# A decoder layer on one core: jobs of the next batch put in other slots of TensorE's order, context turned two batches ahead

## The chip, the cores and the metric

The kernel runs on one core of a Trainium2 chip. The metric is the device time of one execution in microseconds (us). The engines are named as in the profile: PE is TensorE, DVE VectorE, ACT ScalarE, POOL GpSimd and SP the engine that issues most DMAs.

## The reference, cut to what matters

The layer has three parts, each followed by a residual sum and a layer norm: a wavelet mixing of the input, a cross attention of 256 queries to 1601 keys in each of 16 batches, and a mixture of 15 experts. The change is in the cross attention:

```python
def _L0_xattn_ref(query, key_in, value, group_prob, mask, wq_k, wq_b, ...):
    # NUM_HEADS = 16, HIDDEN = 128; query [16, 256, 128], key_in = value = ctx [16, 1601, 128]
    q = _split_heads(query @ wq_k + wq_b, H)
    k = _split_heads(key_in @ wk_k + wk_b, H)
    v = _split_heads(value @ wv_k + wv_b, H)
    logits = jnp.einsum('bhqd,bhkd->bhqk', q, k) / jnp.sqrt(jnp.asarray(dh, q.dtype))
    neg = (1.0 - mask.astype(q.dtype)) * -1000000000.0
    logits = logits + neg[:, None, :, :]
    attn = jax.nn.softmax(logits, axis=-1)
    attn = attn * group_prob[:, None, :, :]
    out = jnp.einsum('bhqk,bhkd->bhqd', attn, v)
    out = out.transpose(0, 2, 1, 3).reshape(query.shape[0], -1, H * dh)
    return out @ wo_k + wo_b
```

`mask` and `group_prob` (here the gate) are [16, 256, 1601] and come from memory for each batch.

## The kernel before

The first function, `cross_pass`, holds the wavelet part as a prologue in eight chunks and then the attention; `experts_pass` follows with the experts. All engines have their programs written out by hand, and semaphores alone tie them together. Nothing is scheduled by a planner: the order of each engine is the order of the code, and two tables, `front_jobs` and `side_jobs`, say at which slot a job is done.

A batch has 4 groups (g) of 4 heads, and a group has 13 slots (t), one for each tile of 128 keys. So a batch has 52 slots, named (g, t) here, and the 16 batches follow one another. In slot (g, t) TensorE does, in this order (`outline`):

- the scores of tile t (L1063, into `ps_s`), for which the exponentials of the slot before must be done;
- a step of the sweep (L1047): query times keys for a later group, to find the largest score of each row. A step fills a pair of banks of `ps_r`, and VectorE reduces it (L802). Slots 0 to 5 of a group do steps 8 to 15 of the next group, slots 6 to 12 steps 0 to 7 of the group after the next; so the first group of the next batch begins in (2, 6). Slots 1, 4 and 10 do two steps ("double slots");
- the job that stands in `front_jobs` for the slot, then the one in `side_jobs`;
- the apply (L1080): values times weights of the tile four slots back (LAG = 4), summed up in `ps_o`. In slot 4 it starts a new group and must wait until ScalarE has copied the last group's sums (`copy_sums`, L668) to `o_sb`;
- the second step of a double slot.

ScalarE takes the exponential (L752, two per slot), copies the results of front jobs out of their bank (`copy_job`), turns the mask into a large negative number (`fill`, L657) and puts two tiles of the gate into PSUM for VectorE (`show_gate`, L678, after slots 1 and 7). GpSimd multiplies nine of a group's 13 tiles by the gate (L573), VectorE the four in `DVE_TILES` one slot later (L1017).

The jobs prepare the next batch. For a front job ScalarE empties the bank, for a side job VectorE:

- ctx0 to ctx3 (L1125) transpose the context, 128 keys a transpose, into `ctx_T`; k0 to k3 (L1130) and v0 to v3 (L1139) make keys and values of it; x1 (L1128) and q (L1136) make the queries; f0 to f6 (L1121) transpose the gate;
- k and q are then split into three bf16 parts in turns of GpSimd (`rest_k`, `split_k`, L545 and L552; `rest_q`, `split_q`) and ScalarE (`cut_k`, `cut_q`, L651 and L646);
- count, total and row (L1149) find the keys that are masked for all queries; top (L1151) transposes a group's row maxima; sum (L1154), turn and out finish a group and the batch before.

SP's queue places the parts of k and q and the maxima into the operand buffers, 14 DMAs for q, 16 for each group of k with the two of row (L410, L416, L423, L469), in the order of the function `cycle` under `block.sync`.

`ps_r` has four banks. Which bank a step or job takes is worked out before the program is built: a job takes the bank that has been held longest, a step the pair (0, 1) or (2, 3) whose later holder is the older one, and `wait_free` waits for the reader of what was there:

```python
            if turn[0] == "m":
                lo = min((0, 2), key=lambda k: (max(since[k:k + 2]), since[k] + since[k + 1]))
                banks_of[turn] = [lo, lo + 1]
            else:
                banks_of[turn] = [min(range(4), key=lambda k: since[k])]
            freed_at[turn] = sorted({holder[k][1] for k in banks_of[turn] if holder[k]})
```

The prologue runs the first batch's jobs and steps between the wavelet chunks, by the table `CHUNK_JOBS`.

Of the kernel before, what the change touches and what calls it, by code (L numbers as in the profile page):

```python
# [72 lines left out]
class CrossShapes:  # L73
# [7 lines left out]
    SHOW = (1, 7)  # L81
# [48 lines left out]
def cross_pass(nc, x, W_qkv, b_qkv, W_out, b_out, weight_q, weight_v, ctx, gate, mask, wq, bq, wk, bk, wv, bv, wo, bo, x1_dram, y2_dram):  # L130
# [34 lines left out]
    with Scope(nc, "x") as s:  # L165
# [141 lines left out]
        fronts = [front_jobs(b == 0, b == B - 1) for b in range(B)]  # L307
# [85 lines left out]
        def _(sp):  # L393
# [86 lines left out]
            def prologue():  # L480
                sp.wait_ge(made, 6)
                place_ones()
                load_x1_q(0)
# [11 lines left out]
                load_ctx(1)  # L495
# [26 lines left out]
        def _(pool):  # L522
# [44 lines left out]
            def cycle(b, u, is_first, is_last):  # L567
                number = front_number[b]
                for g, t, n in walk(b):
# [24 lines left out]
        def _(act):  # L594
# [147 lines left out]
            def cycle(b, u, is_first, is_last):  # L742
                front, side = front_number[b], side_number[b]
                for g, t, n in walk(b):
# [966 lines left out]
```

## Time and profile before

| | us |
|---|---|
| median of 3 runs | 2192.81 (2189.29 to 2195.22) |
| the profiled execution, its own time | 2190.65 |
| its span, first to last instruction | 2189.0 |
| busy in the span: PE, DVE, ACT, POOL | 2010.7, 1727.3, 1392.0, 1500.6 |
| one batch (window of batch 8) | 107.90 |
| granted TensorE clock, mean | 0.966 |

The page of the profile gives each engine's busy time as a share of the span. The span has the prologue up to 161 us, the 16 batches up to some 1875 us, and the expert pass. A share over the whole span mixes these. So the windows view of a single batch is the better guide to the part that the change touches, and the list of waits, taken over whole batches, says what the idle time of an engine was for. In that list a row of PEld is the weight load, which may stand idle while matmuls run; a row of PE is time in which no matmul ran.

### The profile page before, as it was taken

Reading aid. Unit: us, or ns where it says so; the run is one execution under the profiler, and the core shown is the slowest. Engines: PE = TensorE matmul, PEld = TensorE weight load, DVE = VectorE, ACT = ScalarE, POOL = GpSimd, SP = SyncE. Lnnn points to the kernel's source line nnn. Section 1 sums busy time; section 2 is a strip of 40 time slices with the busy share of each in tenths; the row PEclk is TensorE's granted clock in tenths of the full one; section 3 lists DMA queues with packets and bytes.
Section 4 is the critical chain, followed back from the end, with each engine's and each line's share of the span. In section 5 each row is a group of like instructions: output and inputs, shape, how many; then the busy total and the mean of one; then the engine's idle time right before and its main releaser. Section 6 shows DMA issues by size and latency. Waiting matters only on the chain. (4 is left out here: it accounts for less than half of the span.)

```text
span 2189.0 us, 44024 instructions
## 1 busy us (share of the span) xinstructions
PE 2010.7 (92%) x15930; PEld 791.0 (36%) x15930; DVE 1727.3 (79%) x3041; ACT 1392.0 (64%) x2573; POOL 1500.6 (69%) x712
## 2 busy tenths in 40 slices
PE   6899999999999999999999999999999999599998
PEld 4532323233323233333332323233323232276766
DVE  5857878787888787878888878888878887388876
ACT  2307676767676767676767676767777767344443
POOL 0108888888888888888889888888888989300000
PEclk7859999999999999999999999999999999799999
DMA  3312322323232323222223232323232210200000
GB/s 97 102 39 76 78 81 70 85 66 90 63 91 65 89 73 80 76 79 74 77 72 80 69 82 68 82 67 83 67 85 64 69 33 7 58 16 19 11 10 10
DMA packets 112370, 142.33 MB, mean 65 GB/s; under 512 B 19102, under 2 KB 89072, under 8 KB 112160
## 3 DMA queue, kind: packets, MB, share of 16 engines
q1 hardware_dynamic: 81242, 74.75, 14.3%
q10 hardware_dynamic: 30278, 62.73, 9.8%
q8 instruction: 127, 2.08, 0.4%
q0 software_dynamic: 640, 2.10, 0.2%
q14 instruction: 83, 0.68, 0.1%
HBM read 76.75 MB, written 6.29 MB: 38 GB/s over the span
## 5 line engine op out<-in xcount | busy, mean ns | idle before, releaser
L573 POOL TENSOR_TENSOR x_weights<-x_weights,x_gate_T 128x1024 f32<-128x1024 f32 x576 | 1350.6, 2370 | 319.4 <-ACT x_weights L752 318.7
L802 DVE TENSOR_REDUCE x_top<-x_ps_r 128x2 f32<-128x800 f32 (+1 forms) x1024 | 994.4, 988 | 295.4 <-PE x_ps_r L1047 284.5
L752 ACT ACTIVATE x_weights<-x_ps_s 128x512 f32<-128x512 f32 x1664 | 903.7, 596 | 428.6 <-PE x_ps_s L1063 419.9
L1080 PE MATMUL x_ps_o<-x_weights,x_values 128*32 128x512 f32 x6656 | 886.6, 605 | 22.1 <-ACT x_o_sb L668 21.8
L1047 PE MATMUL x_ps_r<-x_k_aug,x_q_aug 57*128 57x400 bf16 (+1 forms) x2048 | 362.0, 338 | 4.0 <-DMA x_k_aug<-x_row_bf 2.5
L1063 PE MATMUL x_ps_s<-x_q_aug,x_k_aug 60*128 60x256 bf16 x3328 | 326.0, 274 | 23.4 <-ACT x_weights L752 9.7
L1063 PEld LDWEIGHTS x_ps_s<-x_q_aug,x_k_aug 60*128 60x128 bf16 x3328 | 110.4, 95 | 592.0 <-ACT x_weights L752 421.5
L1017 DVE TENSOR_TENSOR x_weights<-x_weights,x_ps_g 128x1024 f32<-128x1024 f32 x256 | 309.9, 1210 | 16.6 <-ACT x_weights L752 16.6
L1080 PEld LDWEIGHTS x_ps_o<-x_weights,x_values 128*32 128x32 f32 x6656 | 133.1, 108 | 209.6 <-issue 134.5
L1401 POOL DMA_DIRECT2D out_dram<-moe_res x8 | 6.2, 773 | 293.7 <-DVE moe_res L1622 293.7
L1476 ACT ACTIVATE moe_hT<-moe_ps_h,moe_b 128x512 f32<-128x512 f32 x128 | 87.8, 686 | 140.2 <-PE moe_ps_h L1409 140.2
L1047 PEld LDWEIGHTS x_ps_r<-x_k_aug,x_q_aug 57*128 57x128 bf16 x2048 | 102.3, 94 | 204.9 <-DVE x_top L802 113.4
L1636 DVE SCALAR_TENSOR_TENSOR moe_acc<-moe_ps_y,moe_cw,moe_acc 128x128 f32<-128x128 f32 x480 | 134.6, 342 | 40.2 <-PE moe_ps_y L1417 28.2
L1417 PEld LDWEIGHTS moe_ps_y<-moe_w,moe_hT 128*128 128x128 f32 x960 | 129.1, 197 | 74.7 <-issue 60.0
L1417 PE MATMUL moe_ps_y<-moe_w,moe_hT 128*128 128x128 f32 x960 | 131.2, 281 | 10.9 <-DVE moe_acc L1636 8.5
L1409 PE MATMUL moe_ps_h<-moe_x2T,moe_w 128*128 128x512 f32 x256 | 137.3, 620 | 0.0
L1121 PE MATMUL x_ps_r<-x_ident,x_nat 128*128 128x128 f32 (+1 forms) x416 | 72.2, 295 | 7.4 <-DVE x_top L802 7.4
L678 ACT ACTIVATE x_ps_g<-x_gate_T 128x512 f32<-128x512 f32 x128 | 77.8, 608 | 0.0
L612 ACT ACTIVATE x_gate_T<-x_ps_r 128x512 f32<-128x512 f32 x96 | 57.9, 603 | 29.9 <-PE x_ps_r L1121 29.9
L1130 PE MATMUL x_ps_r<-x_ctx_T,x_w_sb 128*128 128x416 f32 x128 | 60.9, 558 | 12.2 <-DVE x_top L802 12.2
L1139 PE MATMUL x_ps_r<-x_wv_sb,x_ctx_T 128*128 128x128 f32 x416 | 64.1, 295 | 0.0
L552 POOL TENSOR_TENSOR x_k_part<-x_k_f,x_k_part 128x832 bf16<-128x832 f32 x32 | 57.2, 1788 | 5.7 <-ACT x_k_part L651 5.7
(181 smaller groups left out, 1469.9 us busy)
## 6 DMA issues: line engine op xcount, KB each, us to landing
x_k_aug<-x_k_part SPq DMA_DIRECT2D x896, 52.0 KB
x_nat<-in_mask_BxSxS_ik_dram ACTq DMA_DIRECT2D x16, 1601.0 KB, 8.9
x_nat<-in_fside_BxSxS_dram ACTq DMA_DIRECT2D x16, 1601.0 KB, 9.7
x_ctx_nat<-in_ctx_dram SPq DMA_DIRECT2D x16, 768.0 KB
x_q_aug<-x_q_part SPq DMA_DIRECT2D x224, 32.0 KB
x_q_aug<-x_top_part SPq DMA_DIRECT2D x192, 2.0 KB
x_dram<-x_weights ACTq DMA_DIRECT2D x8, 256.0 KB, 2.3
x_x_q<-x_dram SPq DMA_DIRECT2D x16, 128.0 KB, 2.2
```

The lines of the kernel that those rows point to most:

```text
L573: pool.tensor_tensor(w[:, :, 0:SQ], w[:, :, SQ:], gate_T[:, t, :].unsqueeze(1).to_broadcast([P, HG, SQ]), ALU.mult)\
L678: act.activation(ps_g[:, :, :], gate_T[:, lo:hi + 1:hi - lo, :], ACT.Copy).then_inc(gate_shown, 1)
L752: act.activation(w[:, 2 * e:2 * e + 2, SQ:], ps_s[e][:, :].rearrange("p (h q) -> p h q", h=2), ACT.Exp).then_inc(exp_ready, 1)
L802: dve.tensor_reduce(top4[:, :, :].rearrange("p (e i) h -> p e i h", e=2)[:, :, j * QT + qt, part], bank_pair(m)[:, :, 0:PART[part]], AX_X, ...
L1017: dve.tensor_tensor(w[:, :, 0:SQ], w[:, :, SQ:], ps_g[:, MINE.index(t - 1) % 2, :].unsqueeze(1).to_broadcast([P, HG, SQ]), ALU.mult)\
L1047: pe.matmul(ps_m[:, e, 0:n], q_aug[u][rows, NP * g + j, qt * P:(qt + 1) * P], k_aug[rows, NP * g + j, lo:lo + n], start=not add_mask, stop ...
L1063: last = pe.matmul(dst, k_aug[rows, NP * g + j, tile], q_aug[u][rows, NP * g + j, :], start=not general_way, stop=True)
L1080: last = pe.matmul(ps_o[32 * j:32 * j + 32, :], values[u][:, t, (DH + 1) * h:(DH + 1) * h + 32], ring(u, g, t)[:, place, :], start=(t == 0 ...
L1409: pe.matmul(ps_h[e % 2][:, :], w1[:, e, :], x2T[u][:, :], start=True, stop=True).then_inc(h_ready, 1)
L1417: last = pe.matmul(dst[:, tile], hT[e % 2][:, tile], w2[:, e, :], start=True, stop=e < E)
L1476: act.activation(hT[e % 2][:, :], ps_h[e % 2][:, :], ACT.Relu, bias=b1[:, e:e + 1]).then_inc(h_copied, 1)
L1636: last = dve.scalar_tensor_tensor(out=acc[u][:, t, :], in0=ps_y[e % 2][:, t * P:(t + 1) * P], scalar=cw[u][:, t, e:e + 1], in1=acc[u][:, t ...
```

## The change

The tables get new slots, and the calls that stood at fixed slots on ScalarE and GpSimd get names:

```diff
-    SHOW = (1, 7)
+    SHOW = (2, 7)
...
-    FILLS = ((1, 8), (1, 9), (1, 10), (1, 11))
...
+REST_K, CUT_K, SPLIT_K = ((0, 9), (1, 1)), ((0, 11), (1, 6)), ((1, 2), (1, 12))
+REST_Q, CUT_Q, SPLIT_Q = (0, 4), (0, 10), (0, 11)
+LOAD_MASK, NEXT_GATE = (0, 5), (1, 8)
+FILLS = ((0, 12), (1, 2), (1, 3), (1, 5))
...
-    jobs = {(0, 1): "f5", (0, 2): "f6"}
+    jobs = {(0, 0): "f5", (0, 5): "f6"}
...
-        jobs.update({(0, 0): "ctx0", (0, 3): "ctx1", (0, 5): "ctx2", (0, 6): "ctx3", (0, 8): "k0", (0, 10): "k1",
-                     (0, 11): "x1", (0, 12): "k2", (1, 0): "q", (1, 2): "k3", (2, 2): "row",
-                     (3, 4): "f0", (3, 6): "f1", (3, 8): "f2", (3, 10): "f3", (3, 12): "f4"})
+        jobs.update({(0, 1): "x1", (0, 3): "q", (0, 7): "k0", (0, 8): "k1", (0, 10): "k2", (1, 0): "k3", (2, 1): "row", (3, 6): "f0", (3, 8): "f1", (3, 9): "f2", (3, 10): "f3", (3, 12): "f4"})
+    if not late:
+        jobs.update({(2, 9): "ctx0", (2, 12): "ctx1", (3, 0): "ctx2", (3, 3): "ctx3"})
...
-    jobs = {(g + 1, 6): f"sum{g}" for g in range(3)}
-    jobs.update({(g, 7): f"top{g + 1}" for g in range(3)})
+    jobs = {(0, 7): "top1", (1, 7): "top2", (1, 9): "sum0", (2, 6): "sum1", (2, 7): "top3", (3, 9): "sum2"}
...
+        jobs.update({(0, 8): "sum3", (0, 12): "out"})
...
-        jobs.update({(3, 7): "top0", (1, 12): "count", (2, 1): "total",
-                     (1, 10): "v0", (2, 3): "v1", (2, 10): "v2", (3, 1): "v3"})
+        jobs.update({(1, 3): "v0", (1, 6): "count", (1, 8): "v1", (1, 12): "total", (2, 0): "v2", (2, 8): "v3", (3, 7): "top0"})
```

`late` is true for the last two batches. The context of batch b + 2 is now transposed in batch b; the prologue transposes that of batches 0 and 1 (`ctxn0` to `ctxn3`, in the last three chunks), and SP loads it there first:

```diff
-              (0, 1, 2, 3, "f1"),
-              (4, 5, 6, 7, 8, "f2", "f3"),
-              (9, 10, 11, 12, 13, 14, 15, "f4"))
+              (0, 1, 2, 3, "f1", "ctxn0"),
+              (4, 5, 6, 7, 8, "f2", "f3", "ctxn1"),
+              (9, 10, 11, 12, 13, 14, 15, "f4", "ctxn2", "ctxn3"))
...
+                sp.wait_ge(f_read, front_prepared["ctx3"] + 1)
+                load_ctx(1)
                 load_x1_q(0)
```

In TensorE's `outline` the second step moves ahead of the apply in slot 4 (LAG):

```diff
+                    if t == LAG:
+                        for step in steps[1:]:
+                            sweep(*step, general_way)
                     back = g * KT + t - LAG
                     if back >= 0:
                         apply(b, back // KT, back % KT, n - LAG, u)
                     elif not is_first:
                         apply(b - 1, G - 1, KT + back, n - LAG, 1 - u)
-                    for step in steps[1:]:
-                        sweep(*step, general_way)
+                    if t != LAG:
+                        for step in steps[1:]:
+                            sweep(*step, general_way)
```

What this does on TensorE in slots (0, 4), (0, 5) and the head of (0, 6) of a middle batch. Before: scores (L1063), step (L1047), apply (L1080), second step, and in (0, 5) a ctx job (L1125):

```order
L1063 MATMUL x_ps_s<-x_q_aug,x_k_aug 128x256 x4
L1047 MATMUL x_ps_r<-x_k_aug,x_q_aug 128x400 x2
L1080 MATMUL x_ps_o<-x_weights,x_values 32x512 x4
L1047 MATMUL x_ps_r<-x_k_aug,x_q_aug 128x400 x2
L1063 MATMUL x_ps_s<-x_q_aug,x_k_aug 128x256 x4
L1047 MATMUL x_ps_r<-x_k_aug,x_q_aug 128x401 x2
L1125 MATMUL x_ps_r<-x_ident,x_ctx_nat 128x128 x4
L1080 MATMUL x_ps_o<-x_weights,x_values 32x512 x4
```

Now, with the scores on L1066, the step on L1050, the apply on L1083 and f6 on L1126:

```order
L1066 MATMUL x_ps_s<-x_q_aug,x_k_aug 128x256 x4
L1050 MATMUL x_ps_r<-x_k_aug,x_q_aug 128x400 x4
L1083 MATMUL x_ps_o<-x_weights,x_values 32x512 x4
L1066 MATMUL x_ps_s<-x_q_aug,x_k_aug 128x256 x4
L1050 MATMUL x_ps_r<-x_k_aug,x_q_aug 128x401 x2
L1126 MATMUL x_ps_r<-x_ident,x_nat 65x128 x2
L1083 MATMUL x_ps_o<-x_weights,x_values 32x512 x4
```

Both steps of (0, 4) stand ahead of its apply, and (0, 5) has f6 where ctx2 was.

GpSimd from the last `rest_k` of a middle batch to the end of its splits. Before (L573 gates a tile, L545 and L552 are k, L540 is q):

```order
L545 TENSOR_TENSOR x_k_f<-x_k_f,x_k_part 128x832
L573 TENSOR_TENSOR x_weights<-x_weights,x_gate_T 128x4x256
L552 TENSOR_TENSOR x_k_part<-x_k_f,x_k_part 128x832
L573 TENSOR_TENSOR x_weights<-x_weights,x_gate_T 128x4x256
L540 TENSOR_TENSOR x_q_part<-x_x_T,x_q_part 128x256
L573 TENSOR_TENSOR x_weights<-x_weights,x_gate_T 128x4x256
L552 TENSOR_TENSOR x_k_part<-x_k_f,x_k_part 128x832
L573 TENSOR_TENSOR x_weights<-x_weights,x_gate_T 128x4x256 x13
```

Now (L576 gates a tile, L548 and L555 are k):

```order
L548 TENSOR_TENSOR x_k_f<-x_k_f,x_k_part 128x832
L555 TENSOR_TENSOR x_k_part<-x_k_f,x_k_part 128x832
L576 TENSOR_TENSOR x_weights<-x_weights,x_gate_T 128x4x256 x7
L555 TENSOR_TENSOR x_k_part<-x_k_f,x_k_part 128x832
L576 TENSOR_TENSOR x_weights<-x_weights,x_gate_T 128x4x256 x10
```

The second split of k stands behind seven gated tiles, and q's split is further ahead, in group 0.

## Rows read from the trace of the kernel before

**Rows 1.** The page, part 1: busy us, share of the span, instructions.

```profile
PE 2010.7 (92%) x15930; PEld 791.0 (36%) x15930; DVE 1727.3 (79%) x3041; ACT 1392.0 (64%) x2573; POOL 1500.6 (69%) x712
```

**Rows 2.** Windows: batch 8; batches 1 to 14; slots (1,6) to (2,7); prologue.

```profile
core 0: us, PE busy (x) PEld busy (x) DVE busy (x) ACT busy (x) POOL busy (x), PEclk, DMA share, GB/s
1025.60:1133.50 107.90, 101.04 (x888) 33.42 (x884) 88.79 (x124) 77.90 (x147) 93.00 (x44) 1.00 0.29 75
269.00:1783.70 1514.70, 1415.93 (x12382) 467.80 (x12380) 1243.04 (x1723) 1090.52 (x2058) 1302.66 (x603) 1.00 0.29 75
1068.67:1099.35 30.68, 28.64 (x271) 9.93 (x271) 27.53 (x46) 21.73 (x40) 29.53 (x14) 1.00 0.42 112
120.00:140.00 20.00, 19.09 (x55) 9.54 (x54) 8.09 (x19) 1.49 (x3) 0.00 (x0) 0.50 0.04 13
```

**Rows 3.** Timeline of PE in the plain slots (2,8) and (2,9): start us, us.

```profile
1099.35 0.39 PE L1063 MATMUL x_ps_s<-x_q_aug,x_k_aug 60*128 60x256 bf16 x4
...
1100.98 0.39 PE L1063 MATMUL x_ps_s<-x_q_aug,x_k_aug 60*128 60x256 bf16 x4
```

**Rows 4.** Waits, batches 1 to 14: us in total, times, longest us.

```profile
PE x_ps_o L1080 <- ACT x_o_sb L668: 19.9, 42, 0.8
...
PE x_ps_r L1149 <- DVE x_top L802: 14.1, 14, 1.0
...
PE x_ps_r L1128 <- DVE x_top L802: 11.4, 14, 0.8
PE x_ps_r L1130 <- DVE x_top L802: 11.4, 14, 0.8
...
PE x_ps_r L1125 <- DVE x_top L802: 10.1, 14, 0.7
...
PE x_ps_r L1121 <- DVE x_top L802: 6.6, 14, 0.5
...
PEld x_ps_r L1047 <- DMA x_k_aug<-x_row_bf: 5.0, 9, 1.0
```

**Rows 5.** Timeline of PE, batch 8, (0,4) and (0,5).

```profile
1036.53 0.34 PE L1047 MATMUL x_ps_r<-x_k_aug,x_q_aug 57*128 57x400 bf16 x2
1036.71 0.38 PE L1063 MATMUL x_ps_s<-x_q_aug,x_k_aug 60*128 60x256 bf16 x4
...
1037.99 0.66 PE L1125 MATMUL x_ps_r<-x_ident,x_ctx_nat 128*128 128x128 f32 x4 [0.72 <-DVE x_top L802]
```

**Rows 6.** Groups of instructions, batches 1 to 14: busy us, mean ns | idle before.

```profile
L573 POOL TENSOR_TENSOR x_weights<-x_weights,x_gate_T 128x1024 f32<-128x1024 f32 x505 | 1184.4, 2370 | 212.9 <-ACT x_weights L752 212.5
...
L552 POOL TENSOR_TENSOR x_k_part<-x_k_f,x_k_part 128x832 bf16<-128x832 f32 x28 | 50.0, 1786 | 0.0
L657 ACT ACTIVATE x_neg<-x_nat 128x800 bf16<-128x800 int32 (+1 forms) x56 | 49.7, 888 | 0.0
...
L651 ACT ACTIVATE x_k_part<-x_k_f 128x832 bf16<-128x832 f32 x28 | 25.1, 898 | 0.0
```

**Rows 7.** Timeline of SP's queue, batch 8: q, the k parts, row.

```profile
1058.19 20.06 SPq L423 DMA_DIRECT2D x_q_aug<-x_q_part  x14
...
1080.10 9.96 SPq L410 DMA_DIRECT2D x_k_aug<-x_k_part  x14
1090.10 1.67 SPq L416 DMA_DIRECT2D x_k_aug<-x_row_bf  x2
```

**Rows 8.** The mask's load, line 596, its 16 issues.

```profile
DMA to landing us min/median/max: 8.6/8.9/9.9
```

**Rows 9.** Timeline of PE in the prologue: an f job and what follows.

```profile
104.65 1.12 PE L1121 MATMUL x_ps_r<-x_ident,x_nat 128*128 128x128 f32 x4
105.56 0.42 PE L1187 MATMUL x_ps_o<-x_weights 128*128 128x128 f32 x1
```

**Rows 10.** Timelines, batch 10: row's issue on SP's queue, the step in (2,6).

```profile
1306.61 1.67 SPq L416 DMA_DIRECT2D x_k_aug<-x_row_bf  x2
...
1313.10 0.34 PE L1047 MATMUL x_ps_r<-x_k_aug,x_q_aug 57*128 57x400 bf16 x2 [0.77 <-DMA x_k_aug<-x_row_bf]
```

More of the change, by code:

```diff
@@ L87, with front_jobs @@
     LATER = (2, 6)
-    FILLS = ((1, 8), (1, 9), (1, 10), (1, 11))
-def front_jobs(first, last):
-    jobs = {(0, 1): "f5", (0, 2): "f6"}
+REST_K, CUT_K, SPLIT_K = ((0, 9), (1, 1)), ((0, 11), (1, 6)), ((1, 2), (1, 12))
+REST_Q, CUT_Q, SPLIT_Q = (0, 4), (0, 10), (0, 11)
+LOAD_MASK, NEXT_GATE = (0, 5), (1, 8)
+FILLS = ((0, 12), (1, 2), (1, 3), (1, 5))
+def front_jobs(first, last, late):
+    jobs = {(0, 0): "f5", (0, 5): "f6"}
     if not first:
@@ L305, in ring @@
             return weights[(u * SLOTS + g * KT + t) % RING]
-        fronts = [front_jobs(b == 0, b == B - 1) for b in range(B)]
+        fronts = [front_jobs(b == 0, b == B - 1, b >= B - 2) for b in range(B)]
         sides = [side_jobs(b == 0, b == B - 1) for b in range(B)]
@@ L494, in prologue @@
                 place_top(side_prepared["top0"], 0, 0)
-                load_ctx(1)
                 place_k(0, 2, None)
@@ L579, in cycle @@
                         continue
-                    if (g, t) in ((0, 11), (1, 3)):
-                        rest_k(b + 1, g, number)
-                    if (g, t) == (1, 1):
+                    if (g, t) in REST_K:
+                        rest_k(b + 1, REST_K.index((g, t)), number)
+                    if (g, t) == REST_Q:
                         rest_q(b + 1, number)
-                    if (g, t) == (1, 6):
+                    if (g, t) == SPLIT_Q:
                         split_q(b + 1)
-                    if (g, t) in ((1, 5), (1, 8)):
-                        split_k(b + 1, t // 8)
+                    if (g, t) in SPLIT_K:
+                        split_k(b + 1, SPLIT_K.index((g, t)))
             prologue()
@@ L770, in cycle @@
                         continue
-                    if (g, t) == (0, 2):
+                    if (g, t) == LOAD_MASK:
                         load_mask(b + 1)
-                    if (g, t) in C.FILLS:
-                        fill(b + 1, 1 - u, C.FILLS.index((g, t)))
-                    if (g, t) == (1, 12):
+                    if (g, t) in FILLS:
+                        fill(b + 1, 1 - u, FILLS.index((g, t)))
+                    if (g, t) == NEXT_GATE:
                         next_gate(b + 1)
-                    if (g, t) == (1, 4):
+                    if (g, t) == CUT_Q:
                         cut_q(b + 1)
-                    if (g, t) in ((1, 3), (1, 6)):
-                        cut_k(b + 1, t // 6)
+                    if (g, t) in CUT_K:
+                        cut_k(b + 1, CUT_K.index((g, t)))
             def epilogue():
@@ L1093, in job @@
                     pe.wait_ge(gate_loaded, b * 16 + 16)
-                if name == "ctx0":
+                if name in ("ctx0", "ctxn0"):
                     pe.wait_ge(ctx_loaded, b * 32 + 32)
-                if name in ("q", "k0", "k1", "k2", "k3"):
-                    number = front_number[b - 1] if b else front_prepared
-                    pe.wait_ge(f_read, number["x1" if name == "q" else f"ctx{name[1]}"] + 1)
+                if name == "q":
+                    pe.wait_ge(f_read, (front_number[b - 1] if b else front_prepared)["x1"] + 1)
+                if name in ("k0", "k1", "k2", "k3"):
+                    turned = front_number[b - 2][f"ctx{k}"] if b >= 2 else front_prepared[f"ctxn{k}" if b else f"ctx{k}"]
+                    pe.wait_ge(f_read, turned + 1)
                 if name == "x1":
@@ L1218, in prologue @@
                         else:
-                            job(side_prepared[name] if name in SIDE else front_prepared[name], name, 0, 0)
+                            job(side_prepared[name] if name in SIDE else front_prepared[name], name, 1 if name[:4] == "ctxn" else 0, 0)
                 job(side_prepared["top0"], "top0", 0, 0, 0)
@@ L1237, in outline @@
                         job(front[name], name, None, None, side["sum3"])
+                    elif name and name[:3] == "ctx":
+                        job(front[name], name, b + 2, u)
                     elif name:
```

2 lines of the change are left out of this document (removed).

## The prediction

> **What bounds the kernel now.** I read the page's table of engines first, then the windows table, then the list of who waited for whom over 14 whole batches, and then TensorE's timeline at the places where a wait stands. TensorE is busy for 92% of the span, ahead of VectorE with 79% [rows 1]. A batch of the steady part takes about 108 us: the window of batch 8 is 107.90 us with 101.04 of TensorE, 88.79 of VectorE, 77.90 of ScalarE and 93.00 of GpSimd at clock 1.00, and 14 batches together are 1514.70, so 108.19 each [rows 2]. TensorE is the bound, and the question is what its 6.9 idle us per batch are. A plain slot with one step and no job takes 1.63 us from scores to scores (1099.35 to 1100.98) [rows 3]. The change touches nothing of that. What stands above it has names in the list of waits; I count only where the matmuls (PE, not the weight loads PEld) stood idle [rows 4]:
>
> - Before a job's transposes or product, until VectorE's reduction (L802) has emptied a bank: 14.1 us (L1149, row), 11.4 (L1128, x1), 11.4 (L1130, one of the k jobs), 10.1 (L1125, one of the ctx jobs) and 6.6 (L1121, f6), each 14 times, once per batch. The sum is 53.6 us, **3.83 us per batch**.
> - Before the apply (L1080) of slot 4, until ScalarE has copied the last group's sums (L668): 19.9 us in 42 times, three groups of four, **1.42 us per batch**, the longest 0.8.
> - Before the first step in (2,6), until the row DMA has landed: 5.0 us in 9 of 14 batches, at most 1.0.
>
> The place explains the first item. Slot (0,4) issues its second step at 1036.53, and the ctx job of (0,5) starts at 1037.99, after 0.72 us of waiting [rows 5]. The four banks of the ring are two pairs, and the job's bank belongs to the pair that the second step of the double slot has just filled. It waits for that reduction, and one more is ahead of it. All five jobs stand behind a double slot (1, 4 and 10 of a group are double): f6 in (0,2), ctx2 in (0,5), x1 in (0,11), k3 in (1,2), row in (2,2).
>
> **The change, part by part.**
>
> 1. *Jobs away from behind double slots.* x1, row and k3 go to (0,1), (2,1) and (1,0), the ctx jobs to (2,9), (2,12), (3,0) and (3,3). By the order in which banks are given out none of them waits for a second step of the slot before. Only f6 still does, in (0,5), for the second step of (0,4). Its price lies between its own wait today, 0.47 us (6.6 / 14), and ctx2's at that same slot, 0.72 [rows 4, 5]. I take 0.5, since q in (0,3) lengthens that slot and gives VectorE time back. Effect: -3.83 + 0.50 = **-3.3 us per batch**. The jobs' own work on TensorE stays the same.
>
> 2. *Second step ahead of slot 4's apply.* Behind the apply it moves the next scores by 0.18 us (1036.53 to 1036.71) [rows 5]. Ahead of it, it falls into the wait for the sums, and its bank pair is that of an earlier slot. That is -0.18 in (0,4), (1,4) and (2,4). In (1,4) the wait is longest, because a copy of k (L651, 0.898 us) stands ahead of the sums on ScalarE. A mask fill (L657, 0.888) takes its place [rows 6], but v0 now lengthens the slot (1,3) and covers it: -0.3 more, between 0 (it delays as the copy did) and -0.5 (the 0.8 falls to the 0.3 that the other two groups have, (19.9 / 14 - 0.8) / 2). Against it, q's copies now come just ahead of the sums of (0,4), and f0, which fills the wait of (3,4) today, leaves: +0.25 for both. Sum **-0.6 us per batch**, bounds -0.1 and -0.9.
>
> 3. *Less room for VectorE.* From (1,6) to (2,7) VectorE is busy for 27.53 of 30.68 us, 90% [rows 2]. The set of jobs in that stretch stays the same, while row's 1.0 us and 0.2 of slot 4 go, so it becomes 27.53 in 29.5, 93%, and the reductions come two at a time at each double slot. I put **+0.5 us per batch**, between 0 (the 2 us that are left take it all) and +1.7 (rival A).
>
> 4. *GpSimd, SP and the row DMA.* The second split of k moves from (1,8) to (1,12), so GpSimd does seven tiles of 2.370 us ahead of it [rows 6]. By its work laid end to end it ends tile 12 at 56 us after the batch's start and the split (1.786 us) at 57.7. SP has by then put out top2 and twelve k DMAs, for q, whose 14 issues stretch over 20.06 us today and hold everything behind them, is ready about 25 us earlier. Two k DMAs (9.96 / 14 = 0.7 each) and two row DMAs (1.67) follow, so row's issue ends at +60.9 us. Today it ends at 1091.77, that is +66.2 [rows 7]. The step in (2,6) is asked for at +65.5, today at +70.1. The distance stays some 4 to 4.6 us, so the wait stays as it is: 0. The mask is loaded behind f6 in (0,5), lands 8.6 to 9.9 us later [rows 8], at about +22.6, and the first fill in (0,12) asks at +27: covered.
>
> 5. *Context two batches ahead.* In the steady part the four ctx jobs only move. The prologue gets four more (13 transposes), batch 14 loses its own, three of them 0.5 us each: -1.5. In the prologue TensorE is busy for 19.09 of 20 us at clock 0.50, that is 1.2 GHz [rows 2], so they cost in full: an f job of the same four transposes takes 0.91 us there (104.65 to 105.56) [rows 9]. 3.25 x 0.91 = **+3.0 us** once.
> The row shows the lower level while TensorE is 95% busy. The Trainium skill (TensorE: Matmul & The Clock Gate, part 1, on the HAM clock gate) says that sustained activity releases the clock to 2.4 GHz; this stretch does not agree. By that rule these jobs would cost half, and the sum would be 1.5 us lower.
>
> Sum per batch: -3.3 - 0.6 + 0.5 = -3.4. Batches 0 to 14 have it: -51. Batch 14's ctx jobs -1.5, prologue +3.0, and the last batch, where three second steps move ahead of an apply, -0.5. **Total -50 us.** Against the profiled execution's own time, 2190.65 us, that is 2140.6. That execution lies 0.1% below the median of the three runs, 2192.81; against this the sum gives 2142.8. I forecast 2142. The expert pass behind it isn't touched.
>
> **The rivals.**
>
> *A. VectorE takes TensorE's place.* For it: 88.79 us must fit in 104.5 instead of 107.9, in part 3's stretch with 93%, and only two bank pairs stand between the two engines, so that lateness of half a slot is a wait. Against it: 10% of VectorE is free even there. Half of the gain comes back as waits of the step (L1047 today) on the reduction: -1.7 per batch, 2166. Chance 16%.
>
> *B. Nothing comes back*, f6's and the row DMA's waits go too: -3.83 - 0.9 - 0.4 = -5.1 per batch, 2115. Chance 7%.
>
> *C. The second k split becomes the bound; slower.* GpSimd falls behind in group 1, split and row DMA come late, and TensorE stands at the first step in (2,6) with everything queued behind it. In batch 10 row's issue ends at 1308.28 and the step starts at 1313.10, after 0.77 us of waiting [rows 10], so landing takes up to 4.8 us. It decides from where row's issue ends after +60.7; each us beyond costs one per batch, 15 in all. For slower than before the split must end after +61.5, four us behind my count; six us late gives -50 + 90 = +40, 2230. For it: GpSimd is busy 93.00 of 107.9 us, 89% of the new period. Against it: it waits 212.5 us in 14 batches for ScalarE [rows 6], 15 per batch, so it does catch up. Chance 5%.
>
> *D. No effect.* ScalarE, with the work of q, k and the fills in other slots, gives back each wait saved, within 6 us of now. It is busy for only 77.90 of 107.9 us. Chance 6%.
>
> **How the numbers follow.** Forecast 66%, A 16, B 7, C 5, D 6. About 0.3% (6.6 us) is what a measurement of this kernel can tell from no change. Faster by more are the forecast, A and B: 0.89; within, D: 0.06; slower, C: 0.05. The forecast with the bounds of its parts reaches from -4.2 per batch (2130) to -2.4 (2157). The range takes in A and what lies between the forecast and B: 2118 to 2174.
>
> **What would show it.** In the changed profile the waits of job matmuls on the reduction fall from five kinds with 53.6 us to one, f6, with about 7. The apply's wait on the copied sums falls from 19.9 to about 12. The period is 104.3 to 105.2 us and TensorE's share of it 96 or 97%. Part 3 is wrong if the step's waits on the reduction rise by more than 1 us per batch, part 4 if the row DMA's waits exceed 1 us per batch or TensorE waits for GpSimd, part 5 if the stretch before the first scores grows by less than 2 or more than 4.5 us. The forecast as a whole is wrong if the period stays over 106.5.

## The result, and the profile after

The changed kernel takes **2113.68 us** (median of 4 runs, 2110.59 to 2116.98), the kernel before 2192.68 (2189.29 to 2195.22). The ratio is **0.9645, 95% interval 0.9626 to 0.9664**. It is faster, as forecast, but by 79 us and not by 50: 4.3 us below the lower end of the range, and within 2 us of rival B. The profiled execution has a time of its own of 2114.41 us with a span of 2112.8.

The page, part 1, of the changed kernel, answers to [rows 1]:

```profile
PE 2004.0 (95%) x15930; PEld 791.9 (37%) x15930; DVE 1727.5 (82%) x3041; ACT 1382.8 (65%) x2573; POOL 1501.0 (71%) x712
```

The windows (us, then busy us of PE, PEld, DVE, ACT and POOL, the granted clock, DMA share, GB/s): batch 8, a stretch that covers 14 batches, slots (1,6) to (2,7), answer to [rows 2]:

```profile
989.20:1092.10 102.90, 100.85 (x888) 33.54 (x884) 88.75 (x124) 77.25 (x147) 93.00 (x44) 1.00 0.30 79
268.60:1711.10 1442.50, 1412.68 (x12375) 469.31 (x12374) 1244.34 (x1723) 1081.46 (x2057) 1304.36 (x604) 1.00 0.29 79
1028.45:1057.49 29.04, 28.57 (x271) 9.96 (x272) 26.91 (x46) 19.50 (x37) 28.18 (x13) 1.00 0.39 111
```

The work is the same and most of the idle time is gone: in batch 8 TensorE is busy for 100.85 us where it was 101.04, and its idle time went from 6.9 us to 2.05. Its share of the batch is 98%, where I had said 96 or 97%. The list of waits over 14 batches, all rows of TensorE's matmuls (us in total, times, longest), answers to [rows 4]:

```profile
PE x_ps_o L1083 <- ACT x_o_sb L671: 2.9, 14, 0.2
PE x_ps_r L1149 <- ACT x_neg L660: 2.8, 14, 0.2
PE x_ps_r L1135 <- ACT x_k_part L632: 2.4, 14, 0.2
PE x_ps_s L1066 <- ACT x_weights L755: 1.2, 4, 0.3
PE x_ps_r L1050 <- DVE x_top L805: 0.4, 2, 0.3
```

(In this kernel L1066 is the scores, L1050 the step, L1083 the apply, L805 the reduction, L671 the copy of the sums, L1126 the f jobs, L1130 ctx, L1133 x1, L1135 k, L1149 count, L1154 row.) The same list before the change has three more rows that are needed here:

```profile
PE x_ps_s L1063 <- ACT x_weights L752: 4.9, 28, 0.4
PE x_ps_r L1144 <- ACT x_neg L657: 2.8, 14, 0.2
PE x_ps_r L1047 <- DMA x_k_aug<-x_row_bf: 2.5, 5, 0.8
```

The list leaves out gaps under 0.15 us, so a wait that shrinks below that vanishes from it. The five kinds of job waits with 53.6 us have no row any more. f6, for which I had put 7 us, has a gap of 0.14 us per batch in the trace, 2 us in 14. The apply's wait on the copied sums fell from 19.9 us to 2.9 in the list. With the gaps of 0.14 us in (0,4) and (3,4) it is 0.49 us per batch, so about 7 in 14, where I had said about 12. The row DMA has no row either. Little took their place: the step's waits on the reduction are 0.4 us, count waits for its mask as it did before (L1144 there), and only k1's wait for the copy of k0 (L1135) is new.

Where the 76.2 us between the two spans lie, by the starts of the batches' first scores:

| stretch | before, us | after, us | difference |
|---|---|---|---|
| start to first scores | 161.1 | 163.1 | +2.0 |
| batch 0 | 107.8 | 104.85 | -3.0 |
| batches 1 to 13 | 1406.7 (108.21 each) | 1339.5 (103.04 each) | -67.2 (-5.17 each) |
| batch 14 | 108.0 | 101.5 | -6.5 |
| last batch, to its last scores | 88.9 | 88.3 | -0.6 |
| the rest | 316.4 | 315.5 | -0.9 |

### The profile page after: what moved, and what is told of

Its sections match the earlier page's. It is cut to its first block and busy times, and to the rows that moved or that the text cites. A ratio compares the mean times of both kernels' runs of the same rounds, so it can differ in the third digit from the quotient of the medians.

```text
span 2112.8 us, 43964 instructions
## 1 busy us (share of the span) xinstructions
PE 2004.0 (95%) x15930; PEld 791.9 (37%) x15930; DVE 1727.5 (82%) x3041; ACT 1382.8 (65%) x2573; POOL 1501.0 (71%) x712
## 5 line engine op out<-in xcount | busy, mean ns | idle before, releaser
L576 POOL TENSOR_TENSOR x_weights<-x_weights,x_gate_T 128x1024 f32<-128x1024 f32 x576 | 1350.8, 2372 | 245.4 <-ACT x_weights L755 242.9
L805 DVE TENSOR_REDUCE x_top<-x_ps_r 128x2 f32<-128x800 f32 (+1 forms) x1024 | 990.8, 989 | 208.7 <-PE x_ps_r L1050 190.3
L1083 PE MATMUL x_ps_o<-x_weights,x_values 128*32 128x512 f32 x6656 | 886.9, 605 | 7.7 <-ACT x_o_sb L671 3.3
L1050 PE MATMUL x_ps_r<-x_k_aug,x_q_aug 57*128 57x400 bf16 (+1 forms) x2048 | 351.3, 338 | 1.1 <-DVE x_top L805 0.9
L1066 PE MATMUL x_ps_s<-x_q_aug,x_k_aug 60*128 60x256 bf16 x3328 | 326.5, 274 | 18.4 <-ACT x_weights L755 6.8
L1066 PEld LDWEIGHTS x_ps_s<-x_q_aug,x_k_aug 60*128 60x128 bf16 x3328 | 102.5, 94 | 630.6 <-ACT x_weights L755 504.3
L1083 PEld LDWEIGHTS x_ps_o<-x_weights,x_values 128*32 128x32 f32 x6656 | 133.5, 108 | 195.8 <-issue 121.8
L1050 PEld LDWEIGHTS x_ps_r<-x_k_aug,x_q_aug 57*128 57x128 bf16 x2048 | 102.6, 94 | 148.8 <-issue 70.9
L1126 PE MATMUL x_ps_r<-x_ident,x_nat 128*128 128x128 f32 (+1 forms) x416 | 71.9, 294 | 3.0 <-DVE x_top L805 1.0
L1144 PE MATMUL x_ps_r<-x_wv_sb,x_ctx_T 128*128 128x128 f32 x416 | 64.3, 295 | 0.0
L1135 PE MATMUL x_ps_r<-x_ctx_T,x_w_sb 128*128 128x416 f32 x128 | 60.6, 558 | 2.5 <-ACT x_k_part L632 2.5
L548 POOL TENSOR_TENSOR x_k_f<-x_k_f,x_k_part 128x832 f32<-128x832 f32 x32 | 59.1, 1847 | 2.3 <-ACT x_k_part L632 2.3
```

Of the source, the lines that this page charges most:

```text
L576: pool.tensor_tensor(w[:, :, 0:SQ], w[:, :, SQ:], gate_T[:, t, :].unsqueeze(1).to_broadcast([P, HG, SQ]), ALU.mult)\
L805: dve.tensor_reduce(top4[:, :, :].rearrange("p (e i) h -> p e i h", e=2)[:, :, j * QT + qt, part], bank_pair(m)[:, :, 0:PART[part]], AX_X, ...
L1050: pe.matmul(ps_m[:, e, 0:n], q_aug[u][rows, NP * g + j, qt * P:(qt + 1) * P], k_aug[rows, NP * g + j, lo:lo + n], start=not add_mask, stop ...
L1066: last = pe.matmul(dst, k_aug[rows, NP * g + j, tile], q_aug[u][rows, NP * g + j, :], start=not general_way, stop=True)
L1083: last = pe.matmul(ps_o[32 * j:32 * j + 32, :], values[u][:, t, (DH + 1) * h:(DH + 1) * h + 32], ring(u, g, t)[:, place, :], start=(t == 0 ...
```

## The experiments

Every kernel was timed against the kernel before on its own chip, whose medians were 2189.8 us in the first four experiments, 2191.4 in the next four and 2196.0 in the last. A "period" is the usual length of a batch, from scores to scores: 107.94 us before, 102.98 after. (The means of batches 1 to 13, 108.21 and 103.04, hold some longer batches too.) A slot's idle time is its length less TensorE's busy time in it, the median over the batches. It also counts the small gap, about 0.07, that many slots have.

### The jobs alone

The kernel before, with the five jobs moved to slots not behind a double one; total goes to (2,0) and the mask's load goes with f6. Nothing is spread, the context stays one batch ahead, the step stays behind the apply.

```diff
-    jobs = {(0, 1): "f5", (0, 2): "f6"}
+    jobs = {(0, 1): "f5", (0, 4): "f6"}
...
-        jobs.update({(0, 0): "ctx0", (0, 3): "ctx1", (0, 5): "ctx2", (0, 6): "ctx3", (0, 8): "k0", (0, 10): "k1",
-                     (0, 11): "x1", (0, 12): "k2", (1, 0): "q", (1, 2): "k3", (2, 2): "row",
+        jobs.update({(0, 0): "ctx0", (0, 3): "ctx1", (0, 6): "ctx2", (0, 7): "ctx3", (0, 8): "k0", (0, 10): "k1",
+                     (0, 12): "x1", (1, 0): "q", (1, 1): "k2", (1, 3): "k3", (2, 1): "row",
```

> The kernel before with the five waiting jobs in slots that are not behind a double one (f6 in (0,4), ctx1 (0,3), ctx2 (0,6), ctx3 (0,7), x1 (0,12), k2 (1,1), k3 (1,3), row (2,1), total (2,0)), context still one batch ahead, step order as before. Bank theory (each wait is the reduction of the second step of the slot before): the 53.6 us of job waits go, 3.0 to 3.8 us per batch, 2135 to 2148 us. Rival (the gain needs the work to be spread over the groups, since group 0 alone is too dense for ScalarE and VectorE): at least half comes back as waits on those two, 2160 to 2175.

Measured: 2141.42 us, ratio 0.9781 (0.9745 to 0.9816), period 104.57, so -3.4. The spreading isn't needed: where a job stands relative to a double slot decides. The list of waits of TensorE's matmuls shows none of a job on the reduction, and two of the apply:

```profile
PE x_ps_o L1080 <- POOL x_weights L573: 15.0, 14, 1.1
...
PE x_ps_o L1080 <- ACT x_o_sb L668: 4.4, 14, 0.3
```

The 15.0 us are 1.07 per batch and stand in (1,4), where the kernel before waits up to 0.8 for the copied sums [rows 4]. The list names GpSimd; the timeline (start, us) shows two that end together:

```profile
1136.66 2.36 POOL L573 TENSOR_TENSOR x_weights<-x_weights,x_gate_T 128x1024 f32<-128x1024 f32 x1 [0.99 <-ACT x_weights L752]
...
1137.51 0.90 ACT L651 ACTIVATE x_k_part<-x_k_f 128x832 bf16<-128x832 f32 x1
...
1138.29 0.59 ACT L668 ACTIVATE x_o_sb<-x_ps_o 128x512 f32<-128x512 f32 x1
...
1139.03 1.07 PE L1080 MATMUL x_ps_o<-x_weights,x_values 128*32 128x512 f32 x8 [1.07 <-POOL x_weights L573]
```

The copy of the sums (L668) ends at 1138.88, GpSimd's tile at 1139.02, and the apply starts at 1139.03. The copy is the cause. The apply of (1,4) reads tile (1,0), which GpSimd had done before 1135.04; the tile that ends at 1139.02 is (1,3), whose turn comes three slots later. And in every slot 4 where the apply waits, in all kernels of this study, it starts 0.14 us after the end of the sums' copy, as here. With k3 in (1,3), ScalarE has its copies of k ahead of that copy. Less these 0.27 us, the jobs alone give -3.6 of the -3.83 that their waits held.

### The second step behind slot 4's apply again

The changed kernel, with this one part undone.

```diff
-                    if t == LAG:
-                        for step in steps[1:]:
-                            sweep(*step, general_way)
...
-                    if t != LAG:
-                        for step in steps[1:]:
-                            sweep(*step, general_way)
+                    for step in steps[1:]:
+                        sweep(*step, general_way)
```

> The changed kernel with the second step of slot 4 behind the apply again. If the step's order matters both for the 0.18 us of the step and for how early VectorE gets the second reduction: four times 0.18 and f6's wait back from 0.14 to 0.5 us, 1.0 to 1.4 us per batch, 2130 to 2137 us. If only the step's own 0.18 us counts: 0.7 per batch, 2125. If the order is worth nothing: 2114.

Measured: 2132.75 us, ratio 0.9734 (0.97 to 0.9768), period 104.42. The order is worth **1.44 us per batch**. The waits that come back:

```profile
PE x_ps_o L1083 <- ACT x_o_sb L671: 13.8, 42, 0.4
PE x_ps_r L1126 <- DVE x_top L805: 10.1, 14, 0.7
```

The second is f6's: 0.72 us per batch, exactly ctx2's in the same slot before [rows 5]. With the 0.17 or 0.18 us that each of the four slots with t = 4 gets longer, this makes up most of the 1.44. So f6's price is not its own. It depends on when the second step of (0,4) is issued. The changed kernel's timelines of PE and DVE there:

```profile
997.16 0.39 PE L1066 MATMUL x_ps_s<-x_q_aug,x_k_aug 60*128 60x256 bf16 x4
997.39 0.51 PE L1050 MATMUL x_ps_r<-x_k_aug,x_q_aug 57*128 57x400 bf16 x4
998.03 1.06 PE L1083 MATMUL x_ps_o<-x_weights,x_values 128*32 128x512 f32 x8
999.03 0.39 PE L1066 MATMUL x_ps_s<-x_q_aug,x_k_aug 60*128 60x256 bf16 x4
999.26 0.34 PE L1050 MATMUL x_ps_r<-x_k_aug,x_q_aug 57*128 57x401 bf16 x2
999.74 0.43 PE L1126 MATMUL x_ps_r<-x_ident,x_nat 128*65 128x128 f32 x2
```

```profile
997.79 2.87 DVE L805 TENSOR_REDUCE x_top<-x_ps_r 128x2 f32<-128x800 f32 x3
```

Both steps of (0,4) go out together at 997.39 (x4), VectorE takes them back to back from 997.79, and f6 starts at 999.74, with 0.14 us of idle time in its slot. The apply's start at 998.03 is again 0.14 us behind the end of the sums' copy:

```profile
997.29 0.60 ACT L671 ACTIVATE x_o_sb<-x_ps_o 128x512 f32<-128x512 f32 x1
```

### The step ahead, alone

The kernel before, with this one part done.

```diff
+                    if t == LAG:
+                        for step in steps[1:]:
+                            sweep(*step, general_way)
...
-                    for step in steps[1:]:
-                        sweep(*step, general_way)
+                    if t != LAG:
+                        for step in steps[1:]:
+                            sweep(*step, general_way)
```

> The kernel before with only the second step of slot 4 ahead of the apply. In (3,4) both steps use the same pair of banks there, so the step ahead waits for the first one's reduction (about +0.7 us), while (0,4), (1,4) and (2,4) gain 0.18 each and ctx2's wait shrinks by 0.2 to 0.4. Bank theory: -0.3 to +0.2 us per batch, 2187 to 2196 us. Rival (the order is worth its full 1 us per batch wherever it stands): 2176.

Measured: 2184.55 us, ratio 0.9968 (0.9947 to 0.9989), period 107.63, so -0.3, the good end of what I expected; the time lies 2.5 us below its range. The same edit that is worth 1.44 behind the moved jobs is worth 0.3 here. The waits:

```profile
PE x_ps_r L1047 <- DVE x_top L802: 12.5, 14, 0.9
...
PE x_ps_o L1080 <- ACT x_o_sb L668: 8.8, 14, 0.6
```

The first is new, and it stands in (3,4), where f0 is. The timeline of PE:

```profile
1105.59 0.33 PE L1047 MATMUL x_ps_r<-x_k_aug,x_q_aug 57*128 57x400 bf16 x2
1105.85 0.66 PE L1121 MATMUL x_ps_r<-x_ident,x_nat 128*128 128x128 f32 x4
1107.44 0.34 PE L1047 MATMUL x_ps_r<-x_k_aug,x_q_aug 57*128 57x400 bf16 x2 [0.93 <-DVE x_top L802]
```

Both steps of the slot use one pair, so the second waits for the reduction of the first, which ends at 1107.38. The changed kernel has f0 in (3,6), and its (3,4) is 1.88 us long. The 8.8 us, 0.63 per batch, are the sums' copy in (1,4), behind the copy of k, as before the change.

The row that is missing from this list says as much. ctx2 (L1125) still stands in (0,5), behind the double slot, and its wait fell from 0.72 us to 0.14, f6's value in the changed kernel, by the order of the step alone:

```profile
1025.61 0.50 PE L1047 MATMUL x_ps_r<-x_k_aug,x_q_aug 57*128 57x400 bf16 x4
...
1027.95 0.66 PE L1125 MATMUL x_ps_r<-x_ident,x_ctx_nat 128*128 128x128 f32 x4
```

### A job behind a double slot again, and the step ahead in every double slot

Two tests of the bank pairs. The first puts `row` from (2,1) into (2,2); the second issues both steps together in slots 1 and 10 too.

```diff
-        jobs.update({(0, 1): "x1", (0, 3): "q", (0, 7): "k0", (0, 8): "k1", (0, 10): "k2", (1, 0): "k3", (2, 1): "row", (3, 6): "f0", (3, 8): "f1", (3, 9): "f2", (3, 10): "f3", (3, 12): "f4"})
+        jobs.update({(0, 1): "x1", (0, 3): "q", (0, 7): "k0", (0, 8): "k1", (0, 10): "k2", (1, 0): "k3", (2, 2): "row", (3, 6): "f0", (3, 8): "f1", (3, 9): "f2", (3, 10): "f3", (3, 12): "f4"})
```

> The changed kernel with only the row job back behind a double slot, in (2,2). Bank theory: one wait of 0.9 to 1.1 us per batch returns, less the 0.1 that (2,1) gets shorter, 2127 to 2130 us. Rival (in the changed kernel VectorE is ahead, and a job behind a double slot costs little now, as f6 with 0.14): 2115 to 2119.

```diff
-                    if t == LAG:
+                    if t in (1, LAG, 10):
...
-                    if t != LAG:
+                    if t not in (1, LAG, 10):
```

> The changed kernel with the second step ahead of the apply in slots 1 and 10 as well, not only in slot 4. Bank theory: in (0,1), (0,10), (2,1) and (3,10) both steps of the slot have the same pair of banks, so the second would stand until the first one's reduction is done, 0.6 to 1.1 us each as in (3,4) of the run with only the step moved; the other four double slots neither gain nor lose. +2.5 to +4.5 us per batch, 2151 to 2181 us. Rival (an early second step always helps VectorE, wherever it stands): 2105 to 2114.

Measured: `row` in (2,2) gives 2124.03 us, ratio 0.9696 (0.9646 to 0.9745), and a period of 103.70, so +0.72 and less than the bank theory's 0.8 to 1.0: the wait is 0.82 us, and (2,1) gets 0.25 shorter where I had said 0.1. The time lies 3 us below that theory's range and 5 us above the rival's; its two executions are 8.9 us apart, so the period says more. The step ahead everywhere gives 2154.24, ratio 0.9823 (0.9793 to 0.9853), and 105.69, so +2.7. The timeline of the first:

```profile
1048.51 0.29 PE L1154 MATMUL x_ps_r<-x_ident,x_row_c 128*104 128x128 f32 x1 [0.82 <-DVE x_top L805]
```

and the waits of the second, four a batch:

```profile
PE x_ps_r L1050 <- DVE x_top L805: 35.4, 56, 0.9
```

They stand in (0,1), (0,10), (2,1) and (3,10): the double slots that also hold a job and whose two steps thereby fall on one pair. The double slots without a job, 1.66 us long, neither lose nor gain. So early issue costs a wait where both steps get one pair. It paid only in the slots with t = 4, where the apply has to wait anyway.

### The context one batch ahead

The kernel before with the step order and with no job but f6 behind a double slot, and q late: x1 and q in (1,1) and (1,3), because the context's jobs fill group 0. q's rest, cut and split follow.

```diff
-        jobs.update({(0, 0): "ctx0", (0, 3): "ctx1", (0, 5): "ctx2", (0, 6): "ctx3", (0, 8): "k0", (0, 10): "k1",
-                     (0, 11): "x1", (0, 12): "k2", (1, 0): "q", (1, 2): "k3", (2, 2): "row",
-                     (3, 4): "f0", (3, 6): "f1", (3, 8): "f2", (3, 10): "f3", (3, 12): "f4"})
+        jobs.update({(0, 0): "ctx0", (0, 3): "ctx1", (0, 6): "ctx2", (0, 7): "ctx3", (0, 8): "k0", (0, 10): "k1",
+                     (0, 12): "k2", (1, 0): "k3", (1, 1): "x1", (1, 3): "q", (2, 1): "row",
+                     (3, 6): "f0", (3, 8): "f1", (3, 9): "f2", (3, 10): "f3", (3, 12): "f4"})
...
```

> The kernel before with the step order of the change and no job behind a double slot but f6, context still one batch ahead: ctx0, ctx1, ctx2, ctx3 in (0,0), (0,3), (0,6), (0,7), k0 to k3 in (0,8), (0,10), (0,12), (1,0), x1 (1,1), q (1,3), row (2,1), total (2,0), f0 to f4 as in the changed kernel. So q is as late as before. If turning the context two batches ahead has no price of its own on TensorE's waits: a period of 102.9 to 103.4 us as in the changed kernel, 2110 to 2118 us. Rival (its worth is that q comes early and SP's queue is free before row and the maxima): waits of the row or maxima DMAs of 0.5 to 3 us per batch, 2122 to 2160.

Measured: 2167.23 us, ratio 0.9883 (0.9861 to 0.9906), periods from 104.7 to 109.7, median 106.0. The first case is refuted, and the time lies beyond the rival's range too. Two new waits. In (2,6) the row DMA is late, and in (1,7) ScalarE's exponentials are:

```profile
PE x_ps_r L1047 <- DMA x_k_aug<-x_row_bf: 15.6, 11, 3.4
...
ACT x_q_part L646 <- POOL x_x_T L536: 23.4, 14, 1.7
```

```profile
1056.06 0.39 PE L1063 MATMUL x_ps_s<-x_q_aug,x_k_aug 60*128 60x256 bf16 x4 [0.97 <-ACT x_weights L752]
...
1079.45 0.34 PE L1047 MATMUL x_ps_r<-x_k_aug,x_q_aug 57*128 57x400 bf16 x2 [1.14 <-DMA x_k_aug<-x_row_bf]
```

The second line of the first list is a queue seen from outside. ScalarE stands at q's split for 1.7 us until GpSimd has done its part (L536), and the exponentials behind it come late by that much. What the context two ahead is worth by itself no run shows, since here q is late as well and the step order is new. The jobs alone, with the context one ahead and q in its old place, have a period of 104.57, and the change without the step order, with it two ahead, 104.42; but the waits in these differ. What it certainly does is make room for an early q.

### The prologue's context jobs in one place

The changed kernel, with the second batch's four ctx jobs of the prologue in an earlier chunk.

```diff
-              ("v2", "v3", "f0"),
-              (0, 1, 2, 3, "f1", "ctxn0"),
-              (4, 5, 6, 7, 8, "f2", "f3", "ctxn1"),
-              (9, 10, 11, 12, 13, 14, 15, "f4", "ctxn2", "ctxn3"))
+              ("v2", "v3", "f0", "ctxn0", "ctxn1", "ctxn2", "ctxn3"),
+              (0, 1, 2, 3, "f1"),
+              (4, 5, 6, 7, 8, "f2", "f3"),
+              (9, 10, 11, 12, 13, 14, 15, "f4"))
```

> The changed kernel with the second batch's four context jobs all in the fifth chunk of the prologue, where the granted clock is 1.00, instead of in the last three, where it is 0.50. If they cost there what they occupy TensorE (3.25 x 0.46) instead of 3.25 x 0.85: the first scores come about 1 us earlier, 2112 to 2114 us. If ScalarE or a late context load stops the chunk: up to 4 us later.

Measured: 2114.5 us, ratio 0.9642 (0.9613 to 0.9671), no difference. First scores come at 159.9 instead of 163.1, but batch 0 takes 105.92 us instead of 104.85, and the part behind the last scores 317.9 instead of 315.5.

### Two jobs more

First v1 and count exchanged, then f6 and the mask's load one slot later as well.

```diff
-        jobs.update({(1, 3): "v0", (1, 6): "count", (1, 8): "v1", (1, 12): "total", (2, 0): "v2", (2, 8): "v3", (3, 7): "top0"})
+        jobs.update({(1, 3): "v0", (1, 6): "v1", (1, 8): "count", (1, 12): "total", (2, 0): "v2", (2, 8): "v3", (3, 7): "top0"})
```

> The changed kernel with v1 in (1,6) and count in (1,8). Count no longer stands behind the last mask fill of (1,5). If the 0.20 us that TensorE stands there is only that fill: -0.1 to -0.3 us per batch, 2109 to 2113 us. If a wait comes in its place (v1 behind the reduction in (1,6), total behind count): 2114 to 2120.

```diff
-LOAD_MASK, NEXT_GATE = (0, 5), (1, 8)
+LOAD_MASK, NEXT_GATE = (0, 6), (1, 8)
...
-    jobs = {(0, 0): "f5", (0, 5): "f6"}
+    jobs = {(0, 0): "f5", (0, 6): "f6"}
```

> After, with two jobs moved: v1 and count exchange slots ((1,6) and (1,8)), and f6 goes from (0,5) to (0,6), the mask's load with it. The exchange alone took 0.28 us off a batch in count_later (102.98 to 102.70). In after the slot with f6 still stands 0.14 us idle; if that is what is left of the wait for the double slot ahead of it, (0,5) falls to 1.63 and (0,6) becomes 1.93 to 2.00 with no wait: period 102.57 to 102.63, time 2107 to 2112 us, ratio to before about 0.961. Rival: the 0.14 is the rhythm of every slot with a four-transpose job behind scores and moves with the job; then the period stays 102.70 and the time that of count_later, 2112. A rise, period over 102.8, would mean that the mask, loaded one slot later, is waited for at the first fill.

Measured: the exchange gives 2111.91 us, ratio 0.9619 (0.9591 to 0.9648), period 102.70. Both give **2107.95 us, ratio 0.9596 (0.9568 to 0.9624)**, period 102.49, a little below what I had expected: it is the fastest kernel of this study. The list of waits after both:

```profile
PE x_ps_o L1083 <- ACT x_o_sb L671: 2.8, 14, 0.2
PE x_ps_r L1135 <- ACT x_k_part L632: 2.3, 14, 0.2
PE x_ps_s L1066 <- ACT x_weights L755: 1.2, 4, 0.3
PE x_ps_r L1050 <- DVE x_top L805: 0.3, 1, 0.3
```

The row of count's wait for its mask (L1149, 2.8 us) is gone, 0.20 per batch. f6's slot has no 0.14 any more: f6 starts 0.27 us behind the step ahead of it, as in a slot without a wait.

```profile
995.90 0.33 PE L1050 MATMUL x_ps_r<-x_k_aug,x_q_aug 57*128 57x400 bf16 x2
996.17 0.43 PE L1126 MATMUL x_ps_r<-x_ident,x_nat 128*65 128x128 f32 x2
```

## Why the prediction was right in direction and wrong in size

The forecast was -3.4 us per batch, and batches 1 to 13 show -5.17. By its own steps:

1. *Jobs off behind doubles, -3.83 + 0.50.* The first number holds: no job's wait is left in the list, and moving `row` back costs 0.72 where it had been priced at 1.0. (What is left of f6's wait is under 0.15 us and so not in the list.) **The step that failed is f6's price of 0.5.** It came to 0.14, 0.36 less. I took the price between two waits of the kernel before [rows 4, 5], and both were measured with the second step behind the apply. Part 2 moves just that step. Undoing part 2 brings the 0.72 back, with q still in (0,3), and doing part 2 alone takes ctx2's wait in this slot to 0.14 as well. So my reason was wrong too: not q's slot, but the early step gives VectorE its time.
2. *The step ahead of the apply, -0.6.* Mis-sized. The four slots with t = 4 went from 2.05, 2.54, 2.05 and 2.26 us to 1.87, 1.94, 1.74 and 1.88, so -1.47 together. Of this 0.46 is f0's own work, which left (3,4). That leaves **-1.0**. The idle time in these slots went from 0.31, 0.80, 0.31 and 0.00 us to 0.14, 0.20, 0.01 and 0.14. The two gaps of 0.14 are still waits for the copied sums, since the apply starts 0.14 us after the copy's end in all four slots. My charge of 0.25 for q and f0 was too high. q's copies ahead of the sums of (0,4) cost nothing: the sums' copy starts there 0.07 us after the last apply's end, about as in (2,4). f0's leaving costs the 0.14 in (3,4). In (1,4) v0 covers nearly all of the fill: the slot waits 0.20, only 0.06 more than (0,4) and (3,4), so this gain too was larger than the 0.3 I took.
3. *Less room for VectorE, +0.5.* **It came to 0**, the lower bound, and is the largest single miss. From (1,6) to (2,7) VectorE is busy for 26.91 of 29.04 us, 93%, the share that I had worked out. The step's waits on the reduction are 0.4 us in 14 batches. Here a share of 93% came without waits, because pairs alternate and each reduction has a slot to itself. The 35.4 us with both steps ahead everywhere come from the order of the banks, at the same VectorE work. To price a wait from the busy share was also the error behind rival A's 16%. My upper bound does not add up either: with +1.7 for this part the forecast's weak end is -1.7 per batch and not the -2.4 of the prediction.
4. *The row DMA, 0.* I had said that I count only matmuls, but the 5.0 us in 9 times are a row of PEld [rows 4]; of the matmuls the list has 2.5 us in 5 times, about 0.2 per batch. The timing was right: row's issue was to end at +60.9 us of the batch and ends at +60.3, and the step in (2,6) asks at +64.7, where I had said +65.5.

```profile
1047.79 1.67 SPq L418 DMA_DIRECT2D x_k_aug<-x_row_bf  x2
...
1053.86 0.34 PE L1050 MATMUL x_ps_r<-x_k_aug,x_q_aug 57*128 57x400 bf16 x2
```

   (Batch 8 starts at 989.2.) **The step that failed is "the distance stays some 4 to 4.6 us, so the wait stays".** When the step in (2,6) asked, row's issue had ended 3.9 us earlier before the change (+66.2, +70.1), and by my own numbers 4.6 after it (+60.9, +65.5). The "4 to" was a rounding that gave the difference away. Measured, the 3.9 became 4.4, and the wait went. But the distance is not what decides. With `row` back in (2,2) the step follows row's issue by 3.8 us, less than before the change, and doesn't wait in any of the 14 batches. In batch 8 of that run:

```profile
1049.48 1.67 SPq L418 DMA_DIRECT2D x_k_aug<-x_row_bf  x2
...
1054.95 0.34 PE L1050 MATMUL x_ps_r<-x_k_aug,x_q_aug 57*128 57x400 bf16 x2
```

   Before the change steps were late although they started up to 4.81 us after the issue. The kernels fall into two groups. In the four with a late q (before, the jobs alone, the step ahead alone, the context one ahead) q's last DMA is issued at +49 to +53 us of the batch, and in 5 to 14 of 14 batches the step is late, up to 5.8 us behind row's issue. In the seven with an early q it is issued at +30 or +31, and no step is late. So **what I left out is that row's DMA lands sooner after its issue in the kernels with an early q**. That q's own DMAs are what lengthens the landing is not shown: no run moves them alone, and other jobs moved with them.
5. *The prologue, +3.0.* First scores come 1.98 us later, a hair under the 2 that I had called the least. A ctx job there takes 0.85 us (104.67 to 105.52), close to the f job's 0.91 of [rows 9]:

```profile
104.67 1.06 PE L1130 MATMUL x_ps_r<-x_ident,x_ctx_nat 128*128 128x128 f32 x4
105.52 0.64 PE L1192 MATMUL x_ps_o<-x_weights 128*128 128x128 f32 x2
```

   3.25 of these are 2.8 us. One profile can't tell 2.0 from 3.0: the kernels "jobs alone" and "step ahead, alone" have the prologue of the kernel before, and their first scores come at 156.5 and 152.6 instead of 161.1. The granted clock is one thing that differs: in these two it was 1.00 for 6.8 us in the middle of the stretch, and 0.50 throughout in the kernel before. In "jobs alone":

```profile
123.70:130.50 6.80, 6.18 (x31) 3.71 (x30) 2.11 (x12) 0.62 (x2) 0.00 (x0) 1.00 0.12 39
```

   The Trainium skill (TensorE: Matmul & The Clock Gate, part 1, on the HAM clock gate) has the clock released by sustained activity, by which these jobs would have cost half, 1.4 us by my estimate. With that rule the trace does not agree: the job's length is that of the lower level.

The sum: 0.5 (VectorE) + 0.4 (step order) + 0.36 (f6) + 0.2 (row DMA) is 1.46 of the 1.77 us per batch that were missing. The rest is in no part of the prediction. With every gap counted, also the short ones, TensorE's idle time in batches 1 to 13 fell from 7.07 to 2.12 us per batch, and its busy time by 0.21. In the idle time the scores' waits for the exponentials are 1.20 us before and 0.80 after, a term that I didn't have. Some 0.3 us of new small waits stand against it, 0.17 of them k1's in (0,8). Batch 14 gave 6.5, the 5.0 of a batch and the 1.5 of the jobs that it loses. Three of the four missed terms had bounds, and each ended at or beyond the good one. They are not independent: the reduction comes early because the step does, and f6 and VectorE both profit from it. Rival B was this case, -5.1 per batch and 2115 us. I gave it 7% because I took it for several accidents that don't hang together. That its time fits within 2 us is partly luck: it has f6's and the row DMA's waits at 0.5 and 0.4, of which 0.36 and 0.2 were to be had, and doesn't have the exponentials or the busy time.

Rivals A and D did not occur. Rival C did not either, but a late row DMA with TensorE standing in (2,6) is real: the kernel with the context one batch ahead and a late q shows it, at 1.14 us in batch 8 and 3.4 at most.

## What to carry to other kernels

When two parts of a change touch the same wait, price the second with the first already done. Here the price of f6 was read from rows that the other part of the change removes, and the same edit was worth 0.3 us or 1.44 depending on what surrounded it. A wait on a ring of banks is read from who gets which bank, not from the busy share of the engine that empties them: 93% cost nothing with alternating pairs, and one wrong slot cost 0.7. A job that an engine does in another's queue (ScalarE waiting for GpSimd at q's split) delays everything queued behind it, and shows up on TensorE as a wait for the exponentials. And a wait that has left the list may only have shrunk below what the list shows.

## What was not expected of the hardware

TensorE stays at its lower level, 1.2 GHz, through the whole second half of the prologue. A window of it in the changed kernel:

```profile
150.00:163.00 13.00, 13.00 (x30) 3.00 (x29) 7.06 (x8) 0.00 (x0) 0.00 (x0) 0.50 0.30 70
```

It is busy for 13.00 of 13.00 us and granted 0.50. The stretch lasts from 100.6 to 175.7 us, before the change from 100.9 to 172.6, and ends only once the first batch runs. It differs from run to run: "jobs alone" and "step ahead, alone", whose prologue is that of the kernel before, had 6.8 us at 1.00 in it (the row above). Batch 0 begins at the lower level before and after the change, and gained only 3.0 us. At that level its slot (0,2) had less of f6's wait to lose before the change (0.24 us idle, not 0.55), and after it (0,4), with both steps ahead of the apply, is 1.3 us longer than in later batches, where before it was 0.5 longer.

The small row DMAs, from SBUF to SBUF, had no fixed landing time: in the kernel before, they had landed 2.7 us after their issue in some batches (the step of (2,6) started then without a wait), and took 4.8 us in another. With q early they never kept a step waiting, at distances of 3.1 to 5.7 us.
